# Both norms of a layer's input moved to GpSimd, with ScalarE's deviations and first gates in another order

## The edit

GpSimd takes over both norms of each batch: four tiles of h without weights into `xn`, then four of z, each one instruction that subtracts the mean and multiplies by the reciprocal deviation. ScalarE's `make_h` and VectorE's `make_z` and shift are gone. ScalarE's deviations of batch b + 2 stand between the copy of v and `hT_copy` (before: those of b + 3 at the end of the turn). The first gates' exponential stands behind turn 5 instead of 6, their logarithm and second exponential behind turn 6 instead of 6 and 7.

```diff
--- before.py
+++ after.py
@@ -123,11 +123,11 @@
             return n + (HEAD + 1 - k)
 
         SIGNALS = {
-            "pool": ["kk_pool", "r0_c", "m1_low", "r_c", "r_pair", "ids5", "x_b2", "w_low", "og1"],
+            "pool": ["kk_pool", "r0_c", "m1_low", "r_c", "r_pair", "ids5", "xn7", "x_b2", "w_low", "og1"],
             "act": ["xT_copied", "q_copied", "k_copied", "beta", "sgm1", "sq_head",
                     "r0_decay", "r_coef", "p2_copied", "o_sq", "o_std", "x_std",  "hid5",
                     "rows5", "lg5_T", "m0_hid",  "m1_cT", "m1_hid", "m1_high",
-                    "xn7",  "kq_high", "v_copied7", "gk_copied", "sg_7", "gate_ln", "gate_high",
+                    "kq_high", "v_copied7", "gk_copied", "sg_7", "gate_ln", "gate_high",
                     "o1_sq", "sg_silu",   "hid11", "w_high", "lg_exp", "z_std", "e0_high", "xd_high", "m0_high",
                     "xs12", "x_high"],
             "dve": ["stats", "xn", "v_copied", "sg_1", "bk_ready", "kk_dve", "r0_scanned", "r0_prod", "o_row", "r_scanned", "r_prod",
@@ -352,7 +352,7 @@
         PARTS = ((0, 0), (0, 1), (1, 0))
 
         r7 = carve(7)[:, 688:688 + 2 * TILES].rearrange("p (s n) -> p s n", s=2)
-        nm7 = carve(7)[:, 752:752 + TILES]
+        root_table = carve(7)[:, 752:753]
         fetched = [v[:, :].rearrange("p (n c) -> p n c", c=C) for v in (A6, A7)]
 
         block = ctx.enter_context(nc.Block())
@@ -592,6 +592,23 @@
             pool.sem_inc(stage_done, 1)
 
 
+            def normalise7(b):
+                pool.wait_ge(S("h_scalars"), at(b))
+                pool.wait_ge(S("transposed"), 2 * B + at(b, 2))
+                for t in range(NT):
+                    g = b * NT + t
+                    last = pool.tensor_scalar(xn[b % 2][:, t, :], resid[:, g, :], x_mv[:, g, 0:1], r7[:, 1, g:g + 1], SUB, MUL)
+                last.then_inc(S("xn7"), 1)
+                for t in range(NT):
+                    g = b * NT + t
+                    last = pool.tensor_scalar(z[:, g, :], resid[:, g, :], x_mv[:, g, 0:1], r7[:, 0, g:g + 1], SUB, MUL)
+                if b == B - 1:
+                    st.done(last)
+
+            for b in range(B):
+                normalise7(b)
+
+
             def write_c(n):
                 b = n // PAIRS
                 pool.wait_ge(S("r_coef"), at(n))
@@ -822,7 +839,7 @@
                 if e == 2:
                     weights0_high(7)
             stage_end(act, 6)
-            A_(nm7[:, 0:1], epsc[:, 0:1], ACT.Sqrt)
+            A_(root_table, epsc[:, 0:1], ACT.Sqrt)
 
 
             def deviations(b):
@@ -830,15 +847,6 @@
                 v = x_mv[:, bts(b, NT), 1]
                 A_(r7[:, 0, bts(b, NT)], v, ACT.Sqrt, bias=epsc[:, 0:1])
                 A_(r7[:, 1, bts(b, NT)], v, ACT.Sqrt, scale=1.0 + EPS, bias=eps2[:, 0:1]).then_inc(S("x_std"), 1)
-
-            def make_h(b):
-                act.wait_ge(S("transposed"), 2 * B + at(b, 2))
-                act.wait_ge(S("h_scalars"), at(b))
-                for t in range(NT):
-                    g = b * NT + t
-                    last = A_(xn[b % 2][:, t, :], resid[:, g, :], ACT.Identity, scale=r7[:, 1, g:g + 1],
-                              bias=nm7[:, g:g + 1])
-                last.then_inc(S("xn7"), 1)
 
             def hT_copy(b):
                 u = b % 2
@@ -853,6 +861,8 @@
                 A_(kq_hl[:, 0, bts(b, T)], bank(6 + b % 2), ACT.Copy).then_inc(S("kq_high"), 1)
                 act.wait_ge(S("v_mm7"), at(b))
                 A_(v1[:, bts(b, T)], bank(2), ACT.Copy).then_inc(S("v_copied7"), 1)
+                if b + 2 < B:
+                    deviations(b + 2)
                 if b + 1 < B:
                     hT_copy(b + 1)
                 act.wait_ge(S("g_mm7"), at(b))
@@ -860,10 +870,6 @@
                 act.wait_ge(S("gk_mm"), at(b))
                 A_(gate[half, bts(b // 2, T)], bank(5)[half, :], ACT.Identity,
                    bias=cols[half, GKB:GKB + 1]).then_inc(S("gk_copied"), 1)
-                if b + 3 < B:
-                    deviations(b + 3)
-                if b + 2 < B:
-                    make_h(b + 2)
 
             st = Steps(act, s_act)
 
@@ -884,17 +890,15 @@
                 A_(gate_hl[:, 0, c], gate[:, c], ACT.Copy).then_inc(S("gate_high"), 1)
 
             deviations(0)
+            hT_copy(0)
             deviations(1)
-            make_h(0)
-            hT_copy(0)
-            deviations(2)
-            make_h(1)
             for b in range(B):
                 stage7(b)
+                if b == B - 3:
+                    gates_exp(0)
                 if b == B - 2:
-                    gates_exp(0)
                     gates_ln(0)
-            gates_out(0)
+                    gates_out(0)
 
 
             def keys(n):
@@ -1318,14 +1322,7 @@
             def scalars7(b):
                 dve.wait_ge(S("x_std"), B + at(b))
                 ts = bts(b, NT)
-                links.done(V.reciprocal(r7[:, :, ts], r7[:, :, ts]))
-                STT(out=nm7[:, ts], in0=x_mv[:, ts, 0], scalar=-1.0, in1=r7[:, 1, ts], op0=MUL,
-                    op1=MUL).then_inc(S("h_scalars"), 1)
-
-            def make_z(b):
-                for t in range(NT):
-                    g = b * NT + t
-                    TS(z[:, g, :], resid[:, g, :], x_mv[:, g, 0:1], r7[:, 0, g:g + 1], SUB, MUL)
+                V.reciprocal(r7[:, :, ts], r7[:, :, ts]).then_inc(S("h_scalars"), 1)
 
             def kq_low(b, u):
                 dve.wait_ge(S("kq_high"), at(b))
@@ -1345,18 +1342,16 @@
             combine(0)
             scalars7(0)
             combine(1)
-            make_z(0)
             scalars7(1)
             combine(2)
-            make_z(1)
             for b in range(B):
                 if b + 3 < B:
                     combine(b + 3)
                 kq_low(b, b % 2)
                 if b + 2 < B:
                     scalars7(b + 2)
-                    make_z(b + 2)
-            gates(0)
+                if b == B - 2:
+                    gates(0)
             gates_low(0)
```

## What the kernel has to compute

```python
def _layernorm(x, axis=-1, eps=1e-05):
    m = jnp.mean(x, axis=axis, keepdims=True)
    v = jnp.var(x, axis=axis, keepdims=True)
    return (x - m) / jnp.sqrt(v + eps)

def _L1_attn_ref(x, ln_w, ln_b, Wq, Wk, Wv, gk_w1, gk_w2, gk_b2, Wg, rms_w, Wo, W1, b1, W2, b2):
    # _ln, _rms, _gla: norm with weights, root mean square norm, the scan over time
    h = _ln(x, ln_w, ln_b)
    q = (h @ Wq).reshape(Bb, Tt, HEADS, DK)
    k = (h @ Wk).reshape(Bb, Tt, HEADS, DK)
    v = (h @ Wv).reshape(Bb, Tt, HEADS, DV)
    gk = jax.nn.log_sigmoid(h @ gk_w1 @ gk_w2 + gk_b2) / GATE_NORM
    gk = gk.reshape(Bb, Tt, HEADS, DK)
    o = _gla(q * DK ** (-0.5), k, v, gk)
    g = (h @ Wg).reshape(Bb, Tt, HEADS, DV)
    o = _rms(o, rms_w) * (g * jax.nn.sigmoid(g))
    x = x + o.reshape(Bb, Tt, HEADS * DV) @ Wo
    h2 = _ln(x, ln_w, ln_b)
    return x + jax.nn.gelu(h2 @ W1 + b1, approximate=False) @ W2 + b2

# in reference():
    x = x + _L0_ffn_ref(_layernorm(x, axis=-1), ...)
    x = x + _L1_attn_ref(_layernorm(x, axis=-1), ...)
```

## Baseline

| what | us |
|---|---|
| median of three runs (lowest, highest) | 1047.22 (1044.82, 1051.96) |
| the profiled execution's own time, and its span | 1050.66, 1048.9 |
| busy: TensorE, VectorE, ScalarE, GpSimd | 839.0, 665.4, 622.3, 599.1 |
| first combine starts, in the timeline | 462.59 |
| last projection copied out (line 861) | 518.83 + 0.69 |
| first key copy of the recurrence (line 903) | 522.15 + 1.02 |
| four transposes of a batch; two projections one behind the other | 0.66; 1.88 |
| z of a batch on VectorE (line 1328); the shift (line 1322) | 1.11; 0.16 |

### Profiler output for the unedited kernel

How to read it: one execution, slowest core, us unless ns; L and a number is a source line. 1 busy time by engine, 2 the same in 40 slices (tenths; PEclk the granted TensorE clock), 3 DMA queues, 4 the chain that set the end, 5 groups by cost and what they waited for, 6 DMA issues and landing times.

```text
span 1048.9 us, 17773 instructions
## 1 busy us (share of the span) xinstructions
PE 839.0 (80%) x5926; PEld 493.9 (47%) x5926; DVE 665.4 (63%) x1980; ACT 622.3 (59%) x927; POOL 599.1 (57%) x382
## 2 busy tenths in 40 slices
PE   1987557569887728818688837999999999999998
PEld 0334112125333215613233315677777777777776
DVE  4419999955444337649388826775757575666664
ACT  1654233313333326608965624988888888898996
POOL 4005999610644524520077765858686868777776
PEclk9999798987988758968989978999999999999999
DMA  4699100026000030041500000000000000000000
GB/s 127 107 116 224 48 0 0 15 49 177 30 12 5 4 84 10 20 137 44 161 1 0 1 0 1 2 2 11 0 10 10 0 10 0 11 0 10 0 11 12
DMA packets 50133, 38.31 MB, mean 37 GB/s; under 512 B 5483, under 2 KB 42078, under 8 KB 50078
## 3 DMA queue, kind: packets, MB, share of 16 engines
q1 hardware_dynamic: 47006, 35.17, 15.0%
q0 software_dynamic: 3072, 2.51, 0.8%
HBM read 18.05 MB, written 14.88 MB: 31 GB/s over the span
## 4 chain that ended last, share of the span: by engine, by line
PE 59%; DVE 5%; ACT 5%; another core or an unknown queue 4%; issue 3%; POOLq 1%; POOL 1%; DMA 1%; SPq 0%; DVEq 0%; ACTq 0%
PE PS L1578 56%; PE PS L1585 2%; POOLq L178 1%; ACT scratch L839 1%; DVE scratch L1368 1%; POOL scratch L599 1%; DVE A L1246 1%; ACT scratch L755 1%; POOL scratch L604 0%; DVE resid L1310 0%; ACT A L861 0%; PE PS L1954 0%; DMA A<-y_rows 0%; ACT scratch L806 0%
## 5 line engine op out<-in xcount | busy, mean ns | idle before, releaser
L646 POOL TENSOR_TENSOR scratch<-scratch 128x1024 f16<-128x1024 f32 x128 | 272.8, 2134 | 106.3 <-ACT scratch L1004 103.4
L1531 DVE SCALAR_TENSOR_TENSOR resid<-PS,coef,resid 128x128 f32<-128x128 f32 x512 | 144.0, 344 | 136.4 <-PE PS L1578 134.6
L1578 PE MATMUL PS<-A,scratch 128*128 128x128 f16 x3456 | 217.6, 219 | 8.0 <-DVE A L1277 6.7
L1578 PEld LDWEIGHTS PS<-A,scratch 128*128 128x128 f16 x3456 | 204.7, 98 | 40.1 <-DVE A L1277 8.0
L1578 PE MATMUL PS<-A 128*128 (+1 forms) x768 | 188.8, 383 | 0.0
L1000 ACT ACTIVATE scratch<-PS,cols 128x512 f32<-128x512 f32 x256 | 164.3, 685 | 15.0 <-PE PS L1578 14.9
L1578 PE MATMUL PS<-scratch,ident 128*128 128x512 f32 x176 | 98.7, 687 | 61.8 <-DVE scratch L1131 52.3
L1004 ACT ACTIVATE scratch<-scratch 128x1024 f16<-128x1024 f32 x128 | 135.5, 1059 | 5.1
L534 POOL TENSOR_TENSOR scratch<-A 128x1024 f32<-128x1024 f32 x32 | 76.6, 2404 | 88.5 <-DVE A L1107 75.3
L1578 PEld LDWEIGHTS PS<-A 128*128 128x128 f16 x768 | 72.5, 100 | 72.5 <-issue 11.2
L571 POOL DMA_INDIRECT disp<-A,scratch x64 | 62.8, 981 | 73.7 <-DVE scratch L1219 56.3
(11 more groups left out here) (279 smaller groups left out, 1305.0 us busy)
## 6 DMA issues: line engine op xcount, KB each, us to landing
A<-A SPq DMA_DIRECT2D x22, 256.0 KB, 5.6
y_rows<-zeros SPq DMA_DIRECT2D x8, 512.0 KB, 6.3
A<-y_rows SPq DMA_DIRECT2D x16, 256.0 KB, 3.5
disp<-zeros SPq DMA_DIRECT2D x4, 528.0 KB, 19.6
A<-disp SPq DMA_DIRECT2D x4, 528.0 KB, 5.9
resid<-in_L_attn_x SPq DMA_DIRECT2D x8, 256.0 KB, 4.7
A<-scratch SPq DMA_DIRECT2D x8, 256.0 KB, 4.4
A<-in_L_ffn_ew SPq DMA_DIRECT2D x1, 2048.0 KB, 12.0
```

Of the source, the lines that this page charges most:

```text
L646: pool.tensor_tensor(h_low[n % 4], h_full[n % 2], h_high[n % 4], SUB).then_inc(S("m1_low"), 1)
L1531: last = STT(out=resid[:, g, :], in0=bank(4 + e % 2)[:, t * C:(t + 1) * C], scalar=coef[:, t, e:e + 1], in1=resid[:, g, :], op0=MUL, op1=ADD)
L1578: return nc.tensor.matmul(o, l, r, start=start, stop=stop)
```

## Expected

It took a loop of one batch per turn, ScalarE working nearly all of it, as the bound; contention takes most of 5 us, the tail gives 1: about 1 us less, 5 to 6 if mild; 1045.5 us, range 1039.5 to 1050.5.

## On the chip

Slower: a run takes 0.72% more time than it did.

The change makes the kernel slower: 1056.25 us median of 16 runs (1049.27 to 1059.36), against 1048.39 us for the kernel before on the same chips (1044.36 to 1051.96, 16 runs). The ratio is 1.0072, with a 95% interval of 1.0050 to 1.0094: 5 to 10 us more. The profiled execution took 1051.08 us, span 1049.3 us. That is a short one for this kernel. Its first combine starts at 457.07 us instead of 462.59, so the part ahead of the change, which is the same work in both, was 5.5 us quicker in this execution; in the traces of four edits that ran on one chip it lies between 458.79 and 463.31. The two traces are therefore compared by stretches that start with the first combine.

What follows compares the result with a forecast made beforehand.

Steps and rivals of the forecast that it cites:

- A tile takes GpSimd 0.3 to 0.45 us, so a batch's eight take 2.4 to 3.6 us and fit into a turn: Projection loop: GpSimd's eight 128x128 norm tiles were priced from a 0.29 us mask, 2.4 to 3.6 us a batch.
- A combine grows by 1 to 1.9 us beside GpSimd's tiles: Projection loop: contention lengthens VectorE's 1,024-column combine by 1 to 1.9 us, making its turn 5.2 to 6.1 us.
- The rival I named: Projection loop: GpSimd tiles of 0.7 us or more, or doubled combines; turn over 6 us, 1052 us; slower by over 1%: 0.04.
- The tail gets 1 us shorter: Behind the loop to the first key copy: ScalarE loses 1.66 us of norm tiles, waits some 0.7 us for VectorE.
- Were nothing else to happen, TensorE would set the turn, 5 us less: Projection loop without contention: TensorE's 4.45 us a batch sets the turn; some six turns 0.8 us shorter, 5 us less.

## Afterwards

### Why the prediction was wrong

The prediction was a gain of 1 to 2 us, to 1045.5 us, with everything between 1039.5 and 1050.5. The kernel became slower by 0.72%, to 1056.25 us. In the words used here, h is the norm that TensorE transposes and projects, z the norm that is kept as the residual base, a combine VectorE's eight instructions on a batch, and a turn the time of one batch in the projection loop, from one gate copy of ScalarE to the next, counted from 0. The stretch goes from the first combine to the first key copy of the recurrence, in one profiled execution of each kernel.

The main cause is that GpSimd's eight norm tiles of a batch take 6.2 to 7.6 us and set the turn of the projection loop, which had been 5.3 us and became 6.6. One 128x128 tile, minus the mean and times the reciprocal deviation, takes 0.78 us, eight 6.2 us; without a pause GpSimd wrote h of one batch, z of it, h of the next. TensorE's transposes wait for each h, and h waits for the z ahead of it. Over the loop GpSimd was busy for 39.04 of 40.16 us. The stretch from the first combine to the first key copy grew from 59.56 to 65.54 us, which is within the interval of the measured loss (5 to 10 us), and behind it nothing changed. Runs that undo one part show the same:

| kernel | stretch, us | mean of turns 2 to 5, us | ratio to before |
|---|---|---|---|
| before | 59.56 | 5.29 | 1 |
| new order of ScalarE alone | 59.94 | 5.12 | 0.9998 (0.9972 to 1.0024) |
| new order, z on GpSimd, h on ScalarE | 57.81 | 4.90 | 0.9984 (0.9955 to 1.0014) |
| new order, h on GpSimd, z written by nobody | 58.71 | 4.77 | 0.9975 (0.9951 to 1.0000) |
| new order, h on GpSimd, z on VectorE | 63.04 | 5.20 | 1.0035 (1.0006 to 1.0064) |
| the change with half of each z tile's columns left out | 62.31 | 5.48 | a single run |
| the change: new order, both on GpSimd | 65.54 | 6.61 | 1.0072 (1.0050 to 1.0094) |
| both on GpSimd, old order | 67.41 | 6.54 | 1.0083 (1.0051 to 1.0116) |

Point by point:

- **A tile takes GpSimd 0.3 to 0.45 us, so a batch's eight take 2.4 to 3.6 us and fit into a turn.** This step failed, and it decided the sign. I took the price from a mask of 128x128, which had taken 0.29 us on GpSimd. The norm tile took 0.78 us. Its columns cost 3.2 ns each over a fixed 0.38 us, by tiles of 64 columns (0.59 us) beside tiles of 128 (0.79 us). GpSimd's sums and products of two f32 operands stood in the same trace, 1.27 us for 512 columns and 2.40 us for 1,024; that is 2.2 ns for each further column, (2.40 - 1.27) / 512, and was a warning that the mask was too cheap a model. The Trainium skill, in GPSIMD Engine Reference, Engine selection, calls GpSimd's one-input elementwise work "roughly line-rate"; here the trace disagrees, since VectorE wrote four such tiles in 1.11 us and GpSimd in 3.11, and the measurement decides.
- **A combine grows by 1 to 1.9 us beside GpSimd's tiles.** This failed too. The combines took 2.26 to 2.63 us after, 2.30 before, so at most 0.33 us more. GpSimd paid more: four tiles beside a combine took 3.64 us, alone 3.11. That the two get into each other's way agrees with the Trainium skill, SBUF — State Buffer, Who interferes with whom: a VectorE instruction with two SBUF inputs contends with a GpSimd instruction that reads SBUF.
- **The rival I named** was GpSimd at 0.7 us a tile or more, a turn over 6 us and 1052 us. That is what happened: 0.78 us, a turn of 6.56 us in the mean of turns 1 to 5. The time of 1052 was too low by 4 us, and a chance of 0.04 for slower by over 1% left little room for it: the price of the one new instruction was the least certain term of the sum.
- **The tail gets 1 us shorter.** Right in size: from the end of turn 5 to the first key copy 14.19 us before, 13.08 after. The working behind it was right only in part. ScalarE's last 1.66 us of norm tiles are gone from it, but the wait of 0.7 us for VectorE, between the logarithm and the second exponential, did not come: a table load of 1.28 us stands there (517.69 to 518.97 us) and covers VectorE's 0.69 us. With both norms on GpSimd and the old order the tail took 15.43 us, so the gain needs the new order too.
- **The start** was missing in my sum. ScalarE no longer waits for the third combine ahead of its first copy, which comes 12.30 us after the first combine instead of 14.95. In the changed kernel that is used up by the end of turn 0, which ends 18.96 us behind the first combine instead of 18.32. It earns nothing by itself either: with the new order alone VectorE's combines kept their pace, the last 35.7 us behind the first as before, and the kernel took the same time.
- **Were nothing else to happen, TensorE would set the turn, 5 us less.** Too much. With h on GpSimd and z written by nobody, no engine is full. Turns 2 to 5 did fall to 4.77 us, but the stretch fell by 0.85 us only, since turn 1 took 9.0 us: TensorE waits 3.34 us for h there and runs a projection behind that at half speed, 1.97 us instead of 1.07. In the change itself this is not the cause: the clock was 0.51 up to 475.50 us and 1.00 from there to the end of the loop, and the turns were 6.56 us long at the full clock. With both norms on GpSimd in the old order the clock over turns 2 to 5 was 0.87, and they took no longer (6.54 us, 6.61 in the change at 1.00).

What stays open: how the 3.5 us that z on VectorE and h on GpSimd still cost divide between the later h and the lower clock. They lie in turn 1, of 10.8 us instead of 5.2; the four turns behind it took 5.20 us each. Both causes are in its trace (a wait of 4.13 us, then 4.8 us at a granted clock of 0.50), and no run took one away without the other. Nor are they all due to GpSimd: with the new order alone, h on ScalarE, turn 1 took 9.2 us with a wait of 3.45 us. No run shows either whether another order on GpSimd, with the z tiles behind all of h, would have kept them out of TensorE's way.

### What to carry to other kernels

Price an instruction for GpSimd by a row of GpSimd with the same kind of work (arithmetic on f32 with its operands), never by a mask or a fill, and multiply by the count before asking whether it "fits": an idle engine becomes the bound when its new work per turn exceeds the turn (6.2 us here, in turns of 5.3). Move to it what nobody waits for (z alone cost nothing here), and leave on the faster engine what the next engine waits for (h took 3.1 to 3.9 us instead of 1.64). Look for who stands in line behind whom on the new engine: z ahead of the next h turned work without a reader into a wait for all. Look at more than one turn, too: h on GpSimd with z on VectorE left the later turns as they were (5.20 us) and lost its time in a single one.

### What the hardware showed

- GpSimd, subtract and multiply with two values per partition, f32: 0.78 us for 128x128, 0.59 us for 128x64. A single one took up to 1.25 us. Four of 128x128 took 3.11 us with no combine beside them, 3.64 us beside a combine, and 3.94 us beside a combine and VectorE's z tiles.
- VectorE's combine, eight instructions with two SBUF operands each, took 2.26 to 2.63 us beside GpSimd's tiles and 2.30 us with GpSimd idle (with z alone on GpSimd most took 2.47 us and one 2.75). The 512-column subtraction on VectorE took 0.69 us alone and 1.50 to 1.79 us later in the kernel before, beside GpSimd's sums and products of two operands. So the slowdown of a pair cannot be carried from one pair of instructions to another.
- TensorE's granted clock was 1.00 around waits of 1.8 to 2.8 us in the changed kernel's loop. In the kernels with z on VectorE, with z alone on GpSimd, with z left out and with the order alone it fell to the level of 0.50 (1.2 GHz) behind a wait of 4.1, 2.5, 3.3 and 3.5 us, and 128x512 projections took 1.9 us instead of 1.0 there. With both norms on GpSimd in the old order projections of 1.9 us followed waits of 2.53 and 2.18 us. So the length of the last wait alone does not tell whether the clock falls.
